# Distances and trace-back of an alignment stage in one block, in pieces and halves of columns, and a first stage without its zero products

## Chip, cores and metric

One Trainium2 chip, 8 cores, one program on each: core `2b + part` holds batch `b` of 4 and in the end writes 256 of its 512 rows; nothing is exchanged between cores. The metric is the device time of one execution in microseconds (us), that of the slowest core.

## What is computed

Two decoder layers on `x` (4 x 512 x 128, float32): causal self-attention, cross-attention on a context of 77 rows, a mixture of experts, four Mamba layers, an alignment of context and `x`, and a ternary feed-forward. The part that the change works on is the alignment of one batch, with `small` the 77 context rows and `large` the 512 normalised rows of `x`:

```python
D = _pairwise_euclidean(small, large)      # 77 x 512, sqrt(max(aa + bb - 2ab, 0))
R = _dtw_cost(D)                           # R[i,j] = D[i,j] + min(R[i-1,j], R[i,j-1], R[i-1,j-1])
i_idx, j_idx, valid = _backtrack(R, T_small, T_large)   # from (76, 511) to (0, 0), argmin of diagonal, up, left
contrib = small[i_idx] * valid[:, None]
expanded = jnp.zeros((T_large, d)).at[j_idx].add(contrib)
...
x = x + _L1_xattn_ref(ctx_1024, _layernorm(x, axis=-1))
```

## The kernel before

The program is a row of stages, each of one or more blocks; in a block every engine has its own list of instructions, and at its end all five meet. SP issues most DMAs. The order on each engine is the order in which the code is written.

**First stage** (`self_attention_inputs`). VectorE clears `a_nothing` (L258) and TensorE multiplies it with itself 18 times (L338, `WARM`, 128x512 bf16) into a bank that nobody reads, from the start and before it waits for anything that is loaded. Then it transposes the normalised `x` (L162), multiplies with the weights of K and its swapped form (L348, L349), with those of Q, and with those of V (L352); each product of 128x512 float32 is two instructions. VectorE turns K (L270, L271, L280), then Q, and takes remainders (L236); ScalarE and POOL (L330) make three bf16 parts of each, DMAs stack them (L199), and the attention's first score products (L429) wait for the last stack.

**Distances** (`distances`). VectorE normalises `x` tile by tile (`dd_xn`), TensorE transposes the four tiles into one bank (L162), ScalarE copies the whole bank (`dd_xnt`, L2004) and then squares it (`dd_sq`, L2005); TensorE waits for both and makes, for each of four pieces of 128 columns, the sum of a ones-product of the squares (L1995) and the product with the context (L1996). VectorE adds the context's squares and clips (`dd_d`, L2025; `dd_safe`, L2028) for all four pieces, ScalarE makes `exp(-0.5 ln)` of each (L2008, L2010), VectorE the rough root of all four (L2032), ScalarE its square (L2013), and VectorE corrects it, piece by piece, in three steps (L2036, L2039, L2042). SP sends each piece as two lanes of 64 columns (L1964) into `d_dist`, after seven memsets of POOL (L1973 to L1980), which wait for the last normalised tile.

**Costs** (`Accumulation`). Eight lanes of 64 columns run one step apart by two rows: 91 steps on VectorE, each a minimum (L2097), a scan along 64 columns (L2111) and a shuffle to the next lane (L2119). A lane starts when its distances are there (steps 0, 2, ..., 14). Finished rows go by DMA from SP to `d_cur` (L2069) and from ScalarE's queue to `d_above` (L2073), three pieces of rows per lane; the block ends when SP has seen all 48 of them landed. VectorE meanwhile copies the core's own half of `x` (L2124, L2126).

**Trace-back** (`trace_back`, a block of its own). VectorE compares neighbours (`db_diag` L2180, `db_leave` L2181, L2182, L2184, all 77x512), POOL makes `db_enter` (L2168), and a scan gives for every cell where its row is left (L2187); a second scan (`db_start`, L2189) runs beside TensorE, which moves the result one row down (L2244, L2245); a predicated copy and a scan (L2193, L2199) follow, twice. The last, `db_whole`, is transposed in four blocks (L2248), copied (L2161), and 25 hops between VectorE and TensorE walk the path (L2207, L2255). The last rows find start and end per context row (L2217, L2225, L2231), four products (L2267) spread the context, and VectorE adds them to the own rows (L2235).

## Time and profile before

| | us |
|---|---|
| median of 3 runs | 630.78 (629.0 to 642.64) |
| profiled execution, its own time | 630.04 |
| its span, first to last instruction, slowest core (5) | 628.2 |
| spans of the cores | 620.9 to 628.2 |
| VectorE busy | 476.6 (76%) |
| TensorE busy | 386.8 (62%) |
| first stage, to the first score product | 25.49 |
| distances, first instruction to first cost row | 501.87 to 517.38 |
| costs | 517.38 to 574.25 |
| trace-back, to the last addition | 576.86 to 608.95 |

The span is what the trace shows; the 1.84 us beyond it lie before the first and after the last recorded instruction. Times in the trace count from the span's start, on core 5. An instruction's row has its start, its duration, and, where its engine had sat idle, how long and what it waited for. "PEld" is TensorE loading weights, "SPq" a DMA that SP issues. The granted clock is 1.00 at the upper of TensorE's two levels (2.4 GHz) and 0.50 at the lower (1.2 GHz).

### The profile page before, as it was taken

The numbers are of one execution on the slowest core, as the hardware profiler recorded it, in microseconds if no ns is written. First come the engines' busy times: TensorE is split into PE (matmuls) and PEld (weight loads), VectorE is DVE, ScalarE is ACT, GpSimd is POOL, SyncE is SP. The second block draws the span as 40 slices with busy tenths as digits, with TensorE's granted clock in tenths as the row PEclk, the third lists the DMA queues.
The fourth block names the chain that finished last, engine by engine and source line by source line (L and its number), as shares of the span: only waits on it lengthen the run. The fifth ranks groups of instructions, "written<-read, shape, count | busy, mean of one in ns | idle before, by whom it ended". The sixth has DMA issues, their size and how long they took to land. (4 is left out here: it accounts for less than half of the span.)

```text
span 628.2 us, 6854 instructions; the slowest of 8 cores (620.9 to 628.2 us)
## 1 busy us (share of the span) xinstructions
PE 386.8 (62%) x1568; PEld 239.2 (38%) x1568; DVE 476.6 (76%) x1241; ACT 309.7 (49%) x695; POOL 280.8 (45%) x165
## 2 busy tenths in 40 slices
PE   7399898595966079676777768787875530000323
PEld 3188687274444044433444353444442220000111
DVE  5588797486580786989788987989799569998555
ACT  1477784243234648586857768585855130000011
POOL 6403600430230287696968688696969010001000
PEclk9699799698897579889978999788888855555555
DMA  4693000000000715226160616215170000000000
GB/s 106 174 282 113 3 2 1 1 1 1 1 0 3 220 48 160 110 53 218 24 246 0 200 71 180 90 66 204 18 252 1 0 4 7 9 7 7 0 1 9
DMA packets 24588, 45.42 MB, mean 72 GB/s; under 512 B 8042, under 2 KB 14307, under 8 KB 24419
## 3 DMA queue, kind: packets, MB, share of 16 engines
q1 hardware_dynamic: 22723, 43.84, 22.3%
q10 hardware_dynamic: 1824, 1.14, 0.9%
q14 instruction: 28, 0.23, 0.1%
q8 instruction: 13, 0.21, 0.1%
HBM read 42.49 MB, written 0.39 MB: 68 GB/s over the span
## 5 line engine op out<-in xcount | busy, mean ns | idle before, releaser
L1639 POOL TENSOR_TENSOR m_read<-m_state,m_c_rep 128x1024 f32<-128x1024 f32 x62 | 144.6, 2351 | 22.7 <-DVE m_state L1609 7.5
L1528 PE MATMUL bank<-m_read,ident 128*128 128x512 f32 x256 | 129.0, 656 | 24.3 <-POOL m_read L1639 24.3
L1560 ACT ACTIVATE bank<-bank,w_a 128x256 f32<-128x256 f32 (+1 forms) x256 | 101.6, 453 | 25.0 <-DVE m_state L1609 16.7
L1582 POOL TENSOR_TENSOR m_inp<-m_u_kept,m_b_rep 128x1024 f32<-128x1024 f32 x32 | 75.1, 2348 | 62.1 <-DMA m_b_rep<-m_rows 29.1
L1609 DVE TENSOR_TENSOR_SCAN m_state<-bank,m_state,m_inp 128x256 f32<-128x256 f32 x128 | 84.9, 729 | 9.6 <-ACT bank L1560 8.7
L1600 DVE TENSOR_TENSOR_SCAN m_state<-bank,m_inp 128x512 f32<-128x512 f32 x64 | 74.4, 1207 | 17.5 <-ACT bank L1560 17.2
L1528 PEld LDWEIGHTS bank<-m_read,ident 128*128 128x128 f32 x256 | 53.1, 215 | 86.5 <-issue 54.7
L562 ACT ACTIVATE s_prob<-bank,s_shift 128x512 f32<-128x512 f32 x64 | 43.9, 687 | 14.7 <-DVE s_shift L486 14.6
L479 DVE TENSOR_REDUCE s_top<-bank 128x1 f32<-128x512 f32 x64 | 43.9, 685 | 6.7 <-PE bank L429 5.8
L2244 PE MATMUL bank<-db_follow,db_below 77*77 77x512 f16 x2 | 1.3, 633 | 72.1 <-DVE db_follow L2187 70.1
L460 PE MATMUL bank<-s_probt,s_vpad 128*128 128x128 f32 x320 | 42.9, 283 | 0.0
L1582 DVE TENSOR_TENSOR m_inp<-bank,m_b_rep 128x1024 f32<-128x1024 f32 x32 | 38.1, 1212 | 5.3 <-ACT m_u_kept L1546 5.3
L460 PEld LDWEIGHTS bank<-s_probt,s_vpad 128*128 128x128 f32 x320 | 40.1, 200 | 0.1
L2161 ACT ACTIVATE db_table<-bank 128x308 f32<-128x308 f32 x1 | 0.4, 427 | 75.0 <-PE bank L2248 75.0
L1701 PE MATMUL bank<-m_h_t,w_taps 128*128 128x256 f32 x128 | 31.8, 404 | 5.2 <-ACT m_h_t L1745 5.2
L2168 POOL TENSOR_TENSOR db_enter<-w_column,db_diag 77x512 f32<-77x512 f32 x1 | 1.6, 1641 | 68.6 <-DVE db_diag L2180 68.6
L2111 DVE TENSOR_TENSOR_SCAN d_cost<-dc_least,d_cost,d_dist 8x64 f32<-8x64 f32 x90 | 30.5, 339 | 0.3
L1701 PEld LDWEIGHTS bank<-m_h_t,w_taps 128*128 128x128 f32 x128 | 25.0, 200 | 11.1 <-ACT m_h_t L1745 7.5
L2244 PEld LDWEIGHTS bank<-db_follow,db_below 77*77 77x77 f16 x2 | 0.3, 140 | 73.3 <-issue 70.4
L150 ACT ACT_TABLE_LOAD x7 | 9.0, 1283 | 37.8 <-PEq L2157 19.9
L442 PE MATMUL bank<-ident,s_prob 128*128 128x128 f32 x160 | 26.0, 296 | 0.5
L1668 PE MATMUL bank<-m_res,ident 128*128 128x128 f32 x32 | 9.5, 392 | 26.5 <-DVE m_xs L1658 26.5
(430 smaller groups left out, 771.1 us busy)
## 6 DMA issues: line engine op xcount, KB each, us to landing
m_b_rep<-m_rows SPq DMA_DIRECT2D x32, 512.0 KB, 8.1
m_c_rep<-m_rows SPq DMA_DIRECT2D x32, 512.0 KB, 10.3
w_taps<-in_mb_conv SPq DMA_DIRECT2D x1, 2048.0 KB
w_in_w<-in_mb_in SPq DMA_DIRECT2D x1, 1024.0 KB
s_k<-kparts SPq DMA_DIRECT2D x6, 128.0 KB, 2.4
w_out_w<-in_mb_out SPq DMA_DIRECT2D x1, 512.0 KB
s_q<-qparts SPq DMA_DIRECT2D x3, 128.0 KB, 2.3
s_q<-qparts ACTq DMA_DIRECT2D x3, 128.0 KB, 3.6
```

Source lines behind the costliest of these rows:

```text
L442: last = pe.transpose(ptb(hh, kb), prob[:, u % 3, hh, kb * P:(kb + 1) * P], chip.ident[:])
L460: last = pe.matmul(bank[:, 6 + qt % 2, 0:P], vpad[:, kb, h * D:(h + 1) * D], probt[:, u % 2, 2 * kb + hh, :], start=(h == 0 and kb == 0), ...
L479: v.tensor_reduce(top[:, n % 2, hh:hh + 1], bank[:, 2 * (n % 2) + hh, :], AX.X, ALU.max)\
L562: a.activation(prob[:, n % 3, hh, :], bank[:, 2 * (n % 2) + hh, :], ACT.Exp, bias=shift[:, n % 2, hh:hh + 1], scale=SCALE, accum_out=total ...
L1528: done = pe.matmul(self.chip.bank[:, SUM, :], self.chip.ident[:], m.read[:, q % READS, n % PAIR].rearrange("p c t -> p (c t)"), start=(n = ...
L1560: last = a.activation(self.half(DECAY + at % DECAYS, c)[:, first:], step_of(m, k)[:, c, first:], ACT.Exp, scale=m.w.a[:, k // CHUNKS, c, n ...
L1582: return eng.tensor_tensor(lanes(m.inp[:, q % INPUTS]), u.unsqueeze(1).broadcast_to([P, PAIR, NCH, CH]), over_channels(m.b_rep, p), ALU.mult)
L1600: v.tensor_tensor_scan(m.state[:, p, run], self.chip.bank[:, DECAY + at % DECAYS, :], m.inp[:, (k * PAIRS + p) % INPUTS, run], 0.0, ALU.mu ...
L1609: last = v.tensor_tensor_scan(m.state[:, p, run], self.half(DECAY + at % DECAYS, c), m.inp[:, (k * PAIRS + p) % INPUTS, run], before, ALU. ...
L1639: return eng.tensor_tensor(m.read[:, q % READS], lanes(m.state[:, p]), over_channels(m.c_rep, p), ALU.mult)
L1701: last = pe.matmul(self.half(WIDE, n), m.w.taps[:, layer, tap, n * P:(n + 1) * P], m.h_t[:, at + tap:at + tap + CH], start=(tap == 0), sto ...
L2111: v.tensor_tensor_scan(cost[0:NC, at + 1, 1:CW + 1], least[:, at % 2, :], dist[0:NC, at, :], cost[0:NC, at + 1, 0:1] if at > 0 else first[ ...
```

## The change

The first stage loses the 18 zero products and the memset of their operand. Distances and trace-back become one block. In the distances every step works on a piece of 128 columns as soon as it is there: four banks take the four transposes, ScalarE copies and squares piece by piece, TensorE waits piece by piece, VectorE's and ScalarE's orders interleave the pieces, and POOL takes over the correction of the last two pieces, in four steps each. POOL's two memsets of `d_dist` no longer wait for the normalised tiles, and the lanes wait for these two only. In the trace-back the path values are awaited in two groups of lanes (`BANDS`: lanes 0 to 5, or 384 columns, and lanes 6 and 7, or 128); the comparisons run per group, `db_enter` on VectorE; scans, products and predicated copies run in two halves of 256 columns, the second half starting from the first one's last column (`carried`). The half scans of `db_start` move behind the last `db_whole` and behind the two `db_picked` instructions; the copies of the own rows move behind `db_reached`.

```diff
-WARM = 18
...
-                v.memset(nothing[:], 0.0).then_inc(nothing_set, 1)
...
-                pe.wait_ge(nothing_set, 1)
-                for _ in range(WARM):
-                    pe.matmul(bank[:, 7, :], nothing[:, 0:P], nothing[:], start=True, stop=True)
...
+BANDS = (range(0, 6), range(6, NC))
+BAND = BANDS[1].start * CW
+HALVES = 2
+HALF = S // HALVES
...
-        trace_back(chip, c, here_cost, above)
+        back = TraceBack(chip, stage, c, here_cost, above, costs)
+        distances(chip, c, root, dist, cost, here_cost, above, dist_here, costs, back)
+TURNED = (0, 5, 6, 7)
...
+                    piece = lane * DPIECES // NC
+                    if piece < 2:
+                        sp.wait_ge(s["dist"], piece + 1)
+                    else:
+                        sp.wait_ge(s["dist_g"], piece - 1)
...
+                for n in range(2, DPIECES):
+                    at = n - 1
+                    g.wait_ge(s["squared"], n + 1)
+                    g.tensor_tensor(err[:, cols(n)], d2[:, cols(n)], err[:, cols(n)], ALU.subtract)\
+                        .then_inc(s["missed_g"], 1)
+                    g.wait_ge(s["missed_g"], at)
+                    g.tensor_tensor(err[:, cols(n)], err[:, cols(n)], inv[:, cols(n)], ALU.mult)\
+                        .then_inc(s["weighted_g"], 1)
+                    g.wait_ge(s["weighted_g"], at)
+                    g.tensor_scalar(err[:, cols(n)], err[:, cols(n)], 0.5, None, ALU.mult).then_inc(s["halved_g"], 1)
+                    g.wait_ge(s["halved_g"], at)
+                    g.tensor_tensor(root[:, cols(n)], root[:, cols(n)], err[:, cols(n)], ALU.add)\
+                        .then_inc(s["dist_g"], 1)
+                back.pool(g)
...
-                feature_major(pe, chip, xn, s["t_done"], ln.ready)
+                for n in range(DPIECES):
+                    pe.wait_ge(ln.ready, n + 1)
+                    pe.transpose(bank[:, TURNED[n], 0:P], xn[:, n, :], chip.ident[:]).then_inc(s["t_done"], 1)
...
+                    pe.wait_ge(s["xnt_ready"], n + 1)
+                    pe.matmul(out, ct[:], xnt[:, cols(n)], start=True, stop=False)
+                    pe.wait_ge(s["sq_ready"], n + 1)
+                    pe.matmul(out, ones[:], sq[:, cols(n)], start=False, stop=True).then_inc(s["prod"], 1)
+                back.tensor(pe)
...
+    def wait_band(self, eng, n):
+
+        eng.wait_ge(self.stored[n], 2 * 16 * len(BANDS[n]) * len(PIECES))
...
+    def follow_half(self, v, n, half, feed):
...
+        initial = 0.0
+        if half:
+            initial = self.carried[:, n:n + 1]
+            v.wait_ge(s["carry"], n + 1)
+        v.tensor_tensor_scan(to, self.leave[:, cols], feed, initial, ALU.max, ALU.min).then_inc(done, 1)
+        if half == 0:
+            v.wait_ge(done, HALVES * n + 1 if n < STRIDE - 1 else 1)
+            v.tensor_copy(self.carried[:, n:n + 1], to[:, HALF - 1:HALF]).then_inc(s["carry"], 1)
...
+        self.costs.wait_band(v, 0)
+        self.turn_off(v, chain, 0, BAND, s["banded"])
+        v.wait_ge(s["banded"], 1)
+        self.follow_half(v, 0, 0, self.enter[:, 0:HALF])
+        self.costs.wait_band(v, 1)
+        self.turn_off(v, chain, BAND, S, s["banded"])
+        v.wait_ge(s["banded"], 2)
+        self.follow_half(v, 0, 1, self.enter[:, HALF:])
+        for n in range(STRIDE - 1):
+            self.choose(v, n, 0)
+            self.choose(v, n, 1)
+        self.starts(v, slice(0, HALF), 0.0)
```

`turn_off` issues the five comparisons of a group (diagonal, minimum, enter, less or equal, times column), `choose` waits for the two half products of TensorE, copies by predicate and calls `follow_half`.

VectorE in the distances of before, from the last piece's clipping on (`dd_d` squared distances, `dd_inv` their inverse root, `d_root` the root, `dd_err` its error):

```order
L2025 TENSOR_SCALAR dd_d<-bank,dd_cc 77x128
L2028 TENSOR_SCALAR dd_safe<-dd_d 77x128
L2032 TENSOR_TENSOR d_root<-dd_d,dd_inv 77x128 x4
L2036 TENSOR_TENSOR dd_err<-dd_d,dd_err 77x128
L2039 TENSOR_TENSOR dd_err<-dd_err,dd_inv 77x128
L2042 SCALAR_TENSOR_TENSOR d_root<-dd_err,d_root 77x128
```

The same place now:

```order
L2057 TENSOR_SCALAR dd_safe<-dd_d 77x128
L2061 TENSOR_TENSOR d_root<-dd_d,dd_inv 77x128
L2054 TENSOR_SCALAR dd_d<-bank,dd_cc 77x128
L2057 TENSOR_SCALAR dd_safe<-dd_d 77x128
L2066 TENSOR_TENSOR dd_err<-dd_d,dd_err 77x128
L2061 TENSOR_TENSOR d_root<-dd_d,dd_inv 77x128
L2071 TENSOR_TENSOR dd_err<-dd_err,dd_inv 77x128
L2054 TENSOR_SCALAR dd_d<-bank,dd_cc 77x128
L2057 TENSOR_SCALAR dd_safe<-dd_d 77x128
L2076 SCALAR_TENSOR_TENSOR d_root<-dd_err,d_root 77x128
```

The clipping, the rough root and the correction of different pieces stand between each other; before, each step ran over all four pieces.

POOL after the normalised tiles, before (two memsets of the costs' edges, `d_above`, `d_cur`, then the next block):

```order
L1979 MEMSET d_above 77x513
L1980 MEMSET d_cur 77x1
L1956 UNCONDITIONAL_BRANCH
L2164 UNCONDITIONAL_BRANCH
L2168 TENSOR_TENSOR db_enter<-w_column,db_diag 77x512
L2169 MEMSET db_below 77x1
L2170 CAST db_below<-ident 77x76
```

And now:

```order
L1985 MEMSET d_above 77x513
L1986 MEMSET d_cur 77x1
L1991 TENSOR_TENSOR dd_err<-dd_d,dd_err 77x128
L1994 TENSOR_TENSOR dd_err<-dd_err,dd_inv 77x128
L1997 TENSOR_SCALAR dd_err<-dd_err 77x128
L1999 TENSOR_TENSOR d_root<-d_root,dd_err 77x128
```

Four instructions on the error and the root of a piece stand behind the memsets, and the same four again for the next piece; `db_enter` is gone.

VectorE at the end of the costs and the start of the trace-back, before:

```order
L2124 COPY own_resid<-x_resid 128x256
L2126 COPY_PREDICATED own_resid<-w_later,x_resid 128x256
L1956 UNCONDITIONAL_BRANCH
L2176 UNCONDITIONAL_BRANCH
L2180 TENSOR_TENSOR db_diag<-d_above 77x512
L2181 TENSOR_TENSOR db_leave<-d_above 77x512
L2182 TENSOR_TENSOR db_leave<-db_leave,d_cur 77x512
L2184 TENSOR_TENSOR db_leave<-w_column,db_leave 77x512
L2187 SCALAR_TENSOR_TENSOR db_follow<-db_leave,db_enter 77x512
L2189 SCALAR_TENSOR_TENSOR db_start<-db_leave 77x512
```

And now:

```order
L2170 SCALAR_TENSOR_TENSOR d_cost<-dc_least,d_cost,d_dist 8x64
L2228 TENSOR_TENSOR db_diag<-d_above 77x384
L2229 TENSOR_TENSOR db_leave<-d_above 77x384
L2231 TENSOR_TENSOR db_enter<-w_column,db_diag 77x384
L2232 TENSOR_TENSOR db_leave<-db_leave,d_cur 77x384
L2233 TENSOR_TENSOR db_leave<-w_column,db_leave 77x384
L2262 SCALAR_TENSOR_TENSOR db_follow<-db_leave,db_enter 77x256
L2265 CAST db_carried<-db_follow 77x1
L2228 TENSOR_TENSOR db_diag<-d_above 77x128
L2229 TENSOR_TENSOR db_leave<-d_above 77x128
L2231 TENSOR_TENSOR db_enter<-w_column,db_diag 77x128
L2232 TENSOR_TENSOR db_leave<-db_leave,d_cur 77x128
```

The copies of `own_resid` are gone from this place, the comparisons come in 384 and 128 columns, and a scan of 256 columns stands between the two groups.

## Rows read from the trace of the kernel before

**Rows 1.** Timeline, first stage: start, duration (us), engine, line, instruction, [idle before <-releaser].

```profile
11.38 1.02 PE L349 MATMUL bank<-a_xnt,a_wk_swap 128*128 128x512 f32 x2
...
12.52 0.69 DVE L270 TENSOR_TENSOR a_pc<-bank,a_cos 128x512 f32<-128x512 f32 x1 [3.23 <-PE bank L349]
...
13.10 1.02 PE L349 MATMUL bank<-a_xnt,a_wq_swap 128*128 128x512 f32 x2
...
14.52 0.68 DVE L270 TENSOR_TENSOR a_pc<-bank,a_cos 128x512 f32<-128x512 f32 x1
...
25.49 1.04 PE L429 MATMUL bank<-s_k,s_q 64*128 64x512 bf16 x4 [2.35 <-DMA s_q<-qparts]
```

**Rows 2.** Timeline of core 5, the zero products and their weight loads.

```profile
1.20 6.15 PE L338 MATMUL bank<-a_nothing 128*128 128x512 bf16 x18 [1.20 <-DVE a_nothing L258]
...
2.03 0.15 PEld L338 LDWEIGHTS bank<-a_nothing 128*128 128x128 bf16 x1 [0.28 <-issue]
...
5.44 1.42 PEld L338 LDWEIGHTS bank<-a_nothing 128*128 128x128 bf16 x7 [0.28 <-issue]
```

**Rows 3.** Timeline of core 0, the zero products.

```profile
1.20 7.02 PE L338 MATMUL bank<-a_nothing 128*128 128x512 bf16 x18 [1.20 <-DVE a_nothing L258]
```

**Rows 4.** Stretch by engine (PE,PEld,DVE,ACT,POOL busy; clock; DMA), then a weight load in it.

```profile
467.00:468.00 1.00, 1.00 (x5) 0.95 (x5) 1.00 (x2) 0.14 (x1) 1.00 (x2) 0.50 0.05 20
...
469.32 0.34 PEld L1528 LDWEIGHTS bank<-m_read,ident 128*128 128x128 f32 x1 [0.52 <-issue]
```

**Rows 5.** Timeline, distances: transposes, first product, VectorE, queue of SP, first cost row.

```profile
505.68 1.25 PE L162 MATMUL bank<-ident,dd_xn 128*128 128x128 f32 x4 [3.41 <-DVE dd_xn L136]
...
508.19 0.68 PE L1995 MATMUL bank<-dd_sq,dd_ones 128*77 128x128 f32 x2 [1.27 <-ACT dd_sq L2005]
...
509.41 0.35 DVE L2025 TENSOR_SCALAR dd_d<-bank,dd_cc 77x128 f32<-77x128 f32 x1 [3.02 <-PE bank L1996]
...
514.07 0.29 DVE L2042 SCALAR_TENSOR_TENSOR d_root<-dd_err,d_root 77x128 f32<-77x128 f32 x1
...
514.45 6.54 SPq L1964 DMA_DIRECT2D d_dist<-d_root  x8
...
517.38 0.34 DVE L2111 TENSOR_TENSOR_SCAN d_cost<-dc_least,dc_first,d_dist 8x64 f32<-8x64 f32 x1
```

**Rows 6.** Groups by line and form, distances: xcount | busy us, mean ns | idle.

```profile
L2008 ACT ACTIVATE dd_log<-dd_safe 77x128 f32<-77x128 f32 x4 | 1.2, 309 | 2.5 <-DVE dd_safe L2028 2.4
...
L2028 DVE TENSOR_SCALAR dd_safe<-dd_d 77x128 f32<-77x128 f32 x4 | 0.9, 223 | 0.1
```

**Rows 7.** Stretch by engine, DMA share and GB/s last, while distances move.

```profile
516.00:516.50 0.50, 0.00 (x0) 0.00 (x0) 0.47 (x3) 0.00 (x0) 0.00 (x0) 0.50 0.17 32
```

**Rows 8.** Groups by line and form of POOL, whole span.

```profile
L1276 POOL TENSOR_TENSOR w_ws<-w_ws 128x128 f32<-128x128 f32 x1 | 0.5, 454 | 0.0
...
L1277 POOL TENSOR_SCALAR w_ws<-w_ws 128x128 f32<-128x128 f32 x1 | 0.5, 528 | 0.1
```

**Rows 9.** Timeline, first stage: POOL and VectorE on the attention's parts.

```profile
17.95 1.15 POOL L330 TENSOR_TENSOR kparts<-a_rest,kparts 128x512 bf16<-128x512 f32 x1 [1.24 <-ACT kparts L307]
...
18.42 1.23 DVE L236 TENSOR_TENSOR a_rest<-a_turned,qparts 128x512 f32<-128x512 f32 x1 [1.22 <-ACT qparts L301]
```

**Rows 10.** Timeline, last cost row to first hop of the trace-back.

```profile
573.91 0.34 DVE L2111 TENSOR_TENSOR_SCAN d_cost<-dc_least,d_cost,d_dist 8x64 f32<-8x64 f32 x1
...
576.86 0.69 DVE L2180 TENSOR_TENSOR db_diag<-d_above 77x512 f32<-77x512 f32 x1 [1.94 <-PEq L1956]
...
577.63 1.64 POOL L2168 TENSOR_TENSOR db_enter<-w_column,db_diag 77x512 f32<-77x512 f32 x1 [68.63 <-DVE db_diag L2180]
...
578.18 1.63 DVE L2182 TENSOR_TENSOR db_leave<-db_leave,d_cur 77x512 f32<-77x512 f32 x1
...
586.86 1.22 DVE L2199 TENSOR_TENSOR_SCAN db_whole<-db_leave,bank 77x512 f32<-77x512 f32 x1
...
589.40 0.17 DVE L2207 SCALAR_TENSOR_TENSOR db_hit<-w_by_row,db_table 128x4 f32<-128x4 f32 x1 [1.32 <-ACT db_table L2161]
```

More of the change, by code:

```diff
@@ L2057, in __init__ @@
         self.least, self.first = sb("least", [NC, 2, CW]), sb("first", [NC, 1])
-        names = ("set", "least", "row", "passed", "stored", "own_set", "own_x")
+        names = ("set", "least", "row", "passed", "own_set", "own_x")
         self.s = {n: chip.sem("dc_" + n) for n in names}
+        self.stored = [chip.sem(f"dc_stored_{n}") for n in range(len(BANDS))]
     def hand_on(self, eng, c, rows, to):
@@ L2066, in hand_on @@
         at = 1 + DELAY * c
+        stored = self.stored[[c in band for band in BANDS].index(True)]
         eng.wait_ge(s["row"], DELAY * c + end)
         if to == "here":
-            eng.dma_start(here_cost[first:end, cols], cost[c:c + 1, at + first:at + end, 1:]).then_inc(s["stored"], 16)
+            eng.dma_start(here_cost[first:end, cols], cost[c:c + 1, at + first:at + end, 1:]).then_inc(stored, 16)
         else:
@@ new lines, in __init__ @@
+        self.leave, self.diag, self.start = sb("leave", [CTX, S]), sb("diag", [CTX, S]), sb("start", [CTX, S])
+        self.enter, self.reached, self.picked = sb("enter", [CTX, S]), sb("reached", [CTX, OWN]), sb("picked", [CTX, S])
+        self.follow = [sb(f"follow{n}", [CTX, S + 1], F16) for n in range(STRIDE - 1)]
+        self.whole = sb("whole", [CTX, S])
+        self.below = sb("below", [CTX, CTX], F16)
+        self.carried = sb("carried", [CTX, STRIDE])
+        self.ones = sb("ones", [P, P], F16)
@@ new lines, in __init__ @@
+        self.table, self.hit = sb("table", [P, CBLOCKS, CTX]), sb("hit", [P, 2, CBLOCKS])
+        self.part, self.end = sb("part", [P, CTX], F16), sb("end", [1, CTX])
+        self.known, self.led = sb("known", [CTX, 1]), sb("led", [CTX, STRIDE - 1])
+        self.endt, self.startt = sb("endt", [CTX, 1]), sb("startt", [CTX, 1])
+        names = ("step", "banded", "followed", "lowered", "chosen", "table_ready",
+                 "table_turned", "table_here", "carry", "set", "end_set", "hop", "found", "end_done", "onpath", "spread",
+                 "pick", "scanned", "led", "ends")
@@ new lines, in __init__, with looked_up, turn_off @@
+        self.s = {n: chip.sem("db_" + n) for n in names}
+        self.stops = range(CTX - 1, -1, -STRIDE)
+        assert self.stops[-1] < STRIDE
+    def looked_up(self, n, half):
+        at = self.chip.bank[0:CTX, 3 + 2 * n + half, :]
+        return at[:, 0:HALF], at[:, HALF:2 * HALF]
+    def turn_off(self, eng, chain, first, end, done):
+        column = self.chip.early.column[0:CTX, first:end]
+        diag, leave, enter = (t[:, first:end] for t in (self.diag, self.leave, self.enter))
+        up, up_left = self.above[:, 1 + first:1 + end], self.above[:, first:end]
+        chain.at += 1
+        eng.tensor_tensor(diag, up_left, up, ALU.is_le).then_inc(chain.done, 1)
+        chain.do(eng.tensor_tensor(leave, up, up_left, ALU.min))
+        chain.at += 1
+        eng.tensor_tensor(enter, column, diag, ALU.subtract).then_inc(chain.done, 1)
+        chain.do(eng.tensor_tensor(leave, leave, self.here_cost[:, first:end], ALU.is_le))
+        eng.tensor_tensor(leave, column, leave, ALU.mult).then_inc(done, 1)
@@ new lines, in scalar, with pool @@
+    def scalar(self, a):
+        s, bank = self.s, self.chip.bank
+        a.wait_ge(s["table_turned"], 1)
+        a.activation(self.table[:].rearrange("p c i -> p (c i)"), bank[:, 1, 0:CBLOCKS * CTX], ACT.Copy)\
+            .then_inc(s["table_here"], 1)
+    def pool(self, g):
+        s, below, chip = self.s, self.below, self.chip
+        g.memset(below[:, 0:1], 0.0).then_inc(s["set"], 1)
+        g.tensor_copy(below[:, 1:CTX], chip.ident[0:CTX, 0:CTX - 1]).then_inc(s["set"], 1)
+        for f in self.follow:
+            g.memset(f[:, 0:1], 0.0).then_inc(s["set"], 1)
+        g.memset(self.ones[:], 1.0).then_inc(s["set"], 1)
+        g.memset(self.end[:], 0.0).then_inc(s["set"], 1)
@@ new lines, in follow_half @@
+    def follow_half(self, v, n, half, feed):
+        s, cols = self.s, slice(half * HALF, (half + 1) * HALF)
+        if n < STRIDE - 1:
+            to, done = self.follow[n][:, 1 + cols.start:1 + cols.stop], s["followed"]
+        else:
+            to, done = self.whole[:, cols], s["table_ready"]
+        initial = 0.0
[6 more added lines that the diff above has]
+            v.tensor_copy(self.carried[:, n:n + 1], to[:, HALF - 1:HALF]).then_inc(s["carry"], 1)
@@ new lines, in starts, with choose @@
+    def starts(self, v, cols, initial):
+        leave = self.leave[:, cols]
+        v.tensor_tensor_scan(self.start[:, cols], leave, leave, initial, ALU.max, ALU.max).then_inc(self.s["scanned"], 1)
+    def choose(self, v, n, half):
+        s, at = self.s, HALVES * n + half + 1
+        v.wait_ge(s["lowered"], at)
+        to_up, to_left = self.looked_up(n, half)
+        v.copy_predicated(to_up, self.diag[:, half * HALF:(half + 1) * HALF].bitcast(U32), to_left)\
+            .then_inc(s["chosen"], 1)
+        v.wait_ge(s["chosen"], at)
+        self.follow_half(v, n + 1, half, to_up)
```

347 lines of the change are left out of this document (164 added, 183 removed).

## The prediction

> **What bounds the kernel now.** I read the cores first: the slowest, core 5, spans 628.2 us, and its execution took 630.04, so 1.84 lie around the span; the median of the runs shown, 630.78, is 0.74 above that execution. All sums below are made against 630.04. No engine is full over the whole span, so each edit has to be priced in its own stage, and the change touches three: the first 26 us, the distances (501.87 to 517.38) and the way from the last cost row to the first hop. The 91 cost steps between (0.63 each, from 517.38 [rows 5] to 573.91 [rows 10] in 90), the 25 hops and everything from 16 to 500 us stay as they are.
>
> In the first stage the reader is to see a single chain [rows 1]: VectorE's start on K at 12.52 waits for TensorE, its start on Q at 14.52 does not (the Q products end at 13.10 + 1.02 = 14.12, seen 0.12 later, so Q has 0.28 to spare), and the first score product at 25.49 waits for the DMA of the parts made from Q. In the distances VectorE waits for TensorE at 509.41, then is busy until the first cost row at 517.38 [rows 5], which waits for no DMA: lane 0 is sent at 514.45, and its 19.2 KB (16 of them in 516.0 to 516.5) are down by about 516.5 [rows 7], 2.05 after the issue. In the trace-back VectorE starts at 576.86, 2.6 after the last cost row (573.91 + 0.34), behind a wait for the last DMA and the meeting of the engines [rows 10], and reaches the first hop at 589.40.
>
> **Term 1, the zero products: about +2.4.** They feed nothing. What they change is the level of TensorE's clock. On core 5 their weight loads follow each other by 0.15 + 0.28 = 0.43 until 5.44, then seven in 1.42 [rows 2]: ten products ran at the lower level, the rest at the upper, and the products of K and Q that follow run at the upper: two instructions in (13.10 - 11.38) / 2 = 0.86, so 0.43 each [rows 1]. At the lower level the same form takes 0.34 + 0.52 = 0.86, in a stretch of granted clock 0.50 [rows 4]. Without zero products TensorE is idle until the transposes, and I take K's four instructions at 0.86: VectorE starts K 4 x 0.43 = 1.7 later, and about 0.1 more for slower transposes. Q's four decide the rest. If they all run at the lower level, Q comes 3.4 + 0.1 - 0.28 = 3.2 later; with one of them 1.7 + 0.43 + 0.1 - 0.28, about 2.0, with three 2.8. The zero products had ten of their 18 at the lower level on core 5 and, by 7.02 for the 18, some 14 on core 0 [rows 3], so the level rises late on a busy TensorE, and I take the middle, 2.4; ends 1.8 (K alone) and 3.2. Nothing behind can take it up: the remainders, the parts, their DMAs and the score products follow from Q one by one. At 25.49 the clock has long fallen again either way, so the attention starts as before.
>
> **Term 2, distances: about -2.1.** TensorE waits no more for both ScalarE passes over 512 columns. The transposes start at 505.68 and take 1.25 [rows 5]; ScalarE has the first piece copied by about 506.5, so the products start when the transposes leave TensorE, which I put at 506.75 (the last 0.2 of the 1.25 is the way out), instead of 508.19. They stay the bound for a while, 0.85 a piece. The first piece reaches VectorE at 506.75 + (509.41 - 508.19) = 507.97. From there the new order is followed with 0.35 for the sum, 0.22 for the clip, 0.31 for each of ScalarE's two [rows 6], 0.29 for a step of the correction [rows 5], and 0.03 to 0.1 between dependent ones: first piece corrected 3.85 later, at 511.8; VectorE's last instruction of the stage done at 512.9, least and first scan possible at 513.4. SP sends lane 0 at 511.9, and by the 2.05 of before it lands at 513.95. So the wait that is late next is that DMA, and the first cost row comes at about 514.0: -3.4.
>
> Lanes 4 to 7 now come from POOL. It starts its third piece at about 512.6 and takes three two-input instructions of 0.454 and one of 0.528 [rows 8], with gaps 2.1 a piece: done at 514.7 and 516.8. Lane 4 is wanted 8 steps after the first row, 514.0 + 8 x 0.63 = about 519.0, and lane 6 at 521.5; sent by 514.98 and 516.9 they land at 517.1 and 519.0, so the costs hide them, with some 2 to spare. But POOL disturbs VectorE: at 18.42 a VectorE instruction with two SBUF inputs took 1.23 while POOL's ran from 17.95 to 19.10, that is, it ended 0.55 behind POOL's [rows 9], and in the trace-back 1.63 at 578.18 against POOL's 577.63 to 579.27, where its like took 0.69 [rows 10]. Each cost step has one such minimum and a scan on two SBUF inputs. Between 514.0 and 516.8 lie five to six POOL instructions; if each holds VectorE up by half of itself this is 1.3, if by all 2.6, if VectorE slips into the gaps 0. I take 1.3: -2.1, ends -3.5 and -0.7.
> The Trainium skill (SBUF — State Buffer, section "SBUF: two separate sides") has a rule that speaks against moving these steps: a VectorE instruction with two SBUF inputs and a GpSimd instruction that reads SBUF exclude each other, and whichever starts first keeps the shared ports to its end. The two rows agree for the plain two-input form, and no row here shows it for the scan; by the rule both forms wait, and the sum is 1.3 later than mine.
>
> **Term 3, trace-back: about -3.5.** Lane 5's last rows are written four steps before the last row, at 574.25 - 4 x 0.63 = 571.7, and land about 2.1 later, at 573.9. So the first group is there when VectorE has done its last scan, and its comparisons start at 574.2 instead of 576.86. Five on 384 columns, 0.55 each between 0.29 for 128 [rows 5] and 0.69 for 512 [rows 10], neighbours without a dependence overlapping by 0.1: 2.7, to 576.9. The scan of 256 columns lies on the line from 0.34 for 64 to 1.22 for 512 [rows 10], at 0.72; with the copy of its last column 577.8. By then the second group is down (574.25 + 2.1 = 576.4); its five take 1.35, to 579.15, and the second half scan ends at 579.9. Four times a predicated copy (0.45) and a scan (0.72), TensorE's half products always a half ahead, and two more column copies: 5.0, to 584.85. From the end of the last scan, 586.86 + 1.22 = 588.08, the transposes, the table and the hop took until 589.40, 1.3 [rows 10]; with two blocks left instead of four I take 1.0: first hop at 585.85, -3.55. It contains the meeting of engines (2.6), POOL's hold on VectorE (0.94) and TensorE's turn, less the price of halving. Ends: -4.2, if POOL's part and the waits go in full, and -2.2, if each of the six half scans keeps three quarters of 1.22. The half scans of `db_start` lie beside the table's copy and beside the last small products; uncovered each costs 0.72. The own rows' copies lie beside the spread products; uncovered under 1.4.
>
> Sum: 2.4 - 2.1 - 3.5 = -3.2, so 630.04 - 3.2 = 626.8 us.
>
> **Rivals.**
> 1. The zero products were no help: 624.4. The level rises within K's products, or the stacks' DMAs pace the start of the attention anyway. For: those DMAs end the wait at 25.49 [rows 1]. Against: they are issued only when the parts exist, and K was waited for.
> 2. Both shared resources bite: POOL holds VectorE in full and all eight products run at the lower level: +3.2 - 0.8 - 3.5 = -1.1, 628.9. For: [rows 9]. Against: VectorE's short instructions also start first at times. The rule of the Trainium skill named above would make the first half of this certain, for scans too.
> 3. Slower: POOL's two pieces come too late for lanes 4 to 7. If an instruction of 77x128 took what its 77x512 took, 1.64 [rows 10], the second piece would be done at 512.6 + 8 x 1.74 = 526.5 and lane 6 down at 528.7 instead of 521.5: +7.2 in the costs, and 2.4 - 3.4 + 7.2 - 3.5 = +2.7, 632.7. It decides from 0.74 per instruction, where lane 6 is wanted as it lands. Against: 0.454 and 0.528 for 128 columns [rows 8].
> 4. The two groups hide nothing, because the DMAs of lanes 0 to 5 still crowd the queues: the start stays near 576.4, +2.2, 629.0. Against: 2.05 per transfer [rows 7] with one pair per 1.24.
>
> **How the numbers follow.** Forecast 0.56, rival 1 0.15, rival 2 0.14, rival 3 0.08, rival 4 0.07. The ends of the terms give 1.8 - 3.5 - 4.2 = -5.9 and 3.2 - 0.7 - 2.2 = +0.3, that is 624.1 to 630.3; with some 1 us between executions (630.04, 630.78, 629.0) and rival 3 nearly reached, 622.8 to 631.8. Two per cent, about what a measurement of this kernel can tell from no change, are 12.6 us; no case comes near. Faster by more 0.02, within 0.95, slower by more 0.03.
>
> **What would show it.** Right: K's start on VectorE near 14.4 and the first score product near 27.9; first cost row near 514 plus 2.4 for the first stage, with longer steps until POOL is done; comparisons of 384 columns right behind the last scan; last cost row to first hop 11.7 instead of 15.2. Wrong: a score product still at 25.5, a cost step that waits for lane 4 or 6, VectorE idle before the first group.

## The result, and the profile after

| | before | after |
|---|---|---|
| first comparison: median of 6 runs each | 630.77 us | 624.64 us, ratio 0.9915 (0.9890 to 0.9939) |
| second comparison, other chip | 631.89 us (24 runs) | 626.82 us (6 runs), ratio 0.9935 (0.9918 to 0.9952) |
| third comparison, other chip | 632.21 us (17 runs) | 627.3 us (13 runs), ratio 0.9944 (0.9921 to 0.9967) |
| profiled execution, span of its slowest core | 630.04 us, 628.2 | 627.18 us, 624.3 (core 7) |

The medians are over all runs; runs in which a few cores took some 10 us longer, as happens with either kernel, are left out of every ratio and of every mean over runs. The three ratios put the change at 3.5 to 5.4 us faster, well within two per cent.

The slowest core is a poor yardstick for edits of 2 us, because the stretch between the first score product and the distances, which the change does not touch, lasts 469.9 to 477.8 us on the eight cores of the kernel before and 470.6 to 477.3 after. So every stretch was read on all eight cores and averaged. "First" runs from the first product of K to the first score product, "distances" from VectorE's first instruction of that block to the first cost row, "costs" from there to the last cost row, "hop" from there to the first hop (starts of instructions, us; kernels named by their experiment below):

| profiled execution, mean of 8 cores | first | middle | distances | costs | hop | end |
|---|---|---|---|---|---|---|
| before | 15.16 | 473.1 | 15.44 | 56.53 | 15.47 | 38.83 |
| after | 17.48 | 473.0 | 12.42 | 57.07 | 12.00 | 38.92 |
| after, once more | 17.32 | 472.3 | 12.43 | 57.06 | 11.99 | 39.12 |
| before, no zero products | 17.19 | 472.6 | 15.40 | 56.53 | 15.45 | 38.83 |
| after, 18 zero products | 15.18 | 473.2 | 12.41 | 57.08 | 11.74 | 38.98 |
| after, 9 zero products | 17.15 | 473.8 | 12.40 | 57.07 | 11.72 | 38.94 |
| after, groups awaited together | 17.49 | 472.6 | 12.39 | 57.08 | 13.94 | 39.16 |
| before, subtraction on VectorE | 15.20 | 472.8 | 15.32 | 56.52 | 15.17 | 39.18 |
| after, corrections on VectorE | 17.18 | 471.6 | 12.78 | 56.52 | 11.62 | 39.13 |
| after, GpSimd's work doubled | 17.15 | 474.7 | 12.43 | 57.78 | 11.92 | 38.91 |
| after, zero products, TensorE kept busy | 15.15 | 472.5 | 11.65 | 57.10 | 11.75 | 38.94 |
| all three edits | 15.36 | 473.6 | 11.99 | 56.51 | 11.60 | 38.92 |

From before to after: +2.32 - 3.02 + 0.54 - 3.47 + 0.09 = -3.54 us.

The first stage after, on core 7 (timeline, selected rows as in all that follow; it answers to [rows 1]):

```profile
9.24 2.04 PE L340 MATMUL bank<-a_xnt,a_wk 128*128 128x512 f32 x2 [0.78 <-ACT a_xnt L291]
12.79 1.91 PE L340 MATMUL bank<-a_xnt,a_wq 128*128 128x512 f32 x2
13.11 0.69 DVE L266 TENSOR_TENSOR a_pc<-bank,a_cos 128x512 f32<-128x512 f32 x1 [5.17 <-PE bank L341]
14.49 1.17 PE L341 MATMUL bank<-a_xnt,a_wq_swap 128*128 128x512 f32 x2
15.70 0.69 DVE L266 TENSOR_TENSOR a_pc<-bank,a_cos 128x512 f32<-128x512 f32 x1 [0.51 <-PE bank L341]
26.78 0.61 PE L421 MATMUL bank<-s_k,s_q 64*128 64x512 bf16 x2 [2.45 <-DMA s_q<-qparts]
```

VectorE starts on K 3.87 behind the first product (2.07 before), and now it waits for Q too. A pair of Q takes 1.91 at the lower level and 1.17 mostly at the upper (1.02 in [rows 1]): two of Q's four ran late, and a third in part. The levels in this stage are read from the spacing of the products: the granted clock of the profile reads 1.00 from the start of the span on this core, also from 9 to 14, where the products follow each other by 0.85 as in [rows 4] at 0.50.

The distances after, core 7 (timeline; it answers to [rows 5]):

```profile
504.07 0.29 DVE L2079 TENSOR_TENSOR dd_csq<-w_c 77x128 f32<-77x128 f32 x1 [0.32 <-PEq L1863]
507.84 1.25 PE L2008 MATMUL bank<-ident,dd_xn 128*128 128x128 f32 x4 [3.41 <-DVE dd_xn L136]
508.88 0.64 PE L2015 MATMUL bank<-dd_xnt,dd_ct 128*77 128x128 f32 x2
510.05 0.35 DVE L2054 TENSOR_SCALAR dd_d<-bank,dd_cc 77x128 f32<-77x128 f32 x1 [1.49 <-PE bank L2017]
513.49 0.28 DVE L2076 SCALAR_TENSOR_TENSOR d_root<-dd_err,d_root 77x128 f32<-77x128 f32 x1
513.86 6.56 SPq L1969 DMA_DIRECT2D d_dist<-d_root  x8
514.60 0.45 POOL L1991 TENSOR_TENSOR dd_err<-dd_d,dd_err 77x128 f32<-77x128 f32 x1 [5.01 <-ACT dd_err L2030]
514.62 0.58 DVE L2061 TENSOR_TENSOR d_root<-dd_d,dd_inv 77x128 f32<-77x128 f32 x1
516.47 0.40 DVE L2170 TENSOR_TENSOR_SCAN d_cost<-dc_least,dc_first,d_dist 8x64 f32<-8x64 f32 x1 [0.82 <-DMA d_dist<-d_root]
517.25 0.56 DVE L2170 TENSOR_TENSOR_SCAN d_cost<-dc_least,d_cost,d_dist 8x64 f32<-8x64 f32 x1
518.21 0.34 DVE L2170 TENSOR_TENSOR_SCAN d_cost<-dc_least,d_cost,d_dist 8x64 f32<-8x64 f32 x1
518.37 0.45 POOL L1999 TENSOR_TENSOR d_root<-d_root,dd_err 77x128 f32<-77x128 f32 x1
```

The first cost row waits 0.82 for lane 0's transfer, 2.61 behind its issue. While GpSimd works, until 518.82, VectorE's first two scans take 0.40 and 0.56 instead of 0.34, the third 0.34. The last rough root (514.62) takes 0.58 beside GpSimd's 0.45, and 0.28 or 0.29 for the other pieces, but GpSimd takes that piece up only at 516.69. No later scan waits for a lane. The DMA share in slices of 0.2 us (columns: us, granted clock, DMA share, GB/s) shows that lane 0's bytes had passed by 515.6:

```profile
515.40:515.60 0.20, 1.00 0.41 82
515.60:515.80 0.20, 1.00 0.02 3
515.80:516.00 0.20, 1.00 0.00 0
```

The trace-back after, core 7 (timeline; it answers to [rows 10]):

```profile
573.55 0.34 DVE L2170 TENSOR_TENSOR_SCAN d_cost<-dc_least,d_cost,d_dist 8x64 f32<-8x64 f32 x1
574.04 0.56 DVE L2228 TENSOR_TENSOR db_diag<-d_above 77x384 f32<-77x384 f32 x1 [0.15 <-DMA d_above<-d_cost]
576.74 0.69 DVE L2262 TENSOR_TENSOR_SCAN db_follow<-db_leave,db_enter 77x256 f16<-77x256 f32 x1
577.54 0.28 DVE L2228 TENSOR_TENSOR db_diag<-d_above 77x128 f32<-77x128 f32 x1
578.90 0.75 DVE L2262 TENSOR_TENSOR_SCAN db_follow<-db_leave,db_carried,db_enter 77x256 f16<-77x256 f32 x1
583.60 0.74 DVE L2262 TENSOR_TENSOR_SCAN db_whole<-db_leave,db_carried,bank 77x256 f32<-77x256 f32 x1
585.41 0.17 DVE L2308 SCALAR_TENSOR_TENSOR db_hit<-w_by_row,db_table 128x4 f32<-128x4 f32 x1 [0.49 <-ACT db_table L2238]
```

VectorE's gap between last cost row and comparisons has shrunk to 0.15 (0.15 to 0.51 on the eight cores), the second group (577.54) is there when it is wanted, and the hop follows the last scan start by 11.86.

### The profile page after: what moved, and what is told of

It is laid out like the page before. It is cut to its first block and busy times, and to the rows that moved or that the text cites. A ratio compares the mean times of both kernels' runs of the same rounds, so it can differ in the third digit from the quotient of the medians.

```text
span 624.3 us, 6845 instructions; the slowest of 8 cores (617.7 to 624.3 us)
## 1 busy us (share of the span) xinstructions
PE 387.4 (62%) x1554; PEld 242.4 (39%) x1554; DVE 475.8 (76%) x1249; ACT 310.5 (50%) x701; POOL 282.4 (45%) x172
## 5 line engine op out<-in xcount | busy, mean ns | idle before, releaser
L1520 PE MATMUL bank<-m_read,ident 128*128 128x512 f32 x256 | 127.2, 648 | 22.0 <-POOL m_read L1631 22.0
L2351 PE MATMUL bank<-db_follow,db_below 77*77 77x256 f16 x4 | 1.7, 428 | 67.6 <-DVE db_follow L2262 67.6
L1700 PE MATMUL bank<-m_h_t,w_in_w 128*128 128x256 f32 x32 | 13.9, 578 | 23.4 <-ACT m_xs L1743 23.4
```

What stands on the lines that cost most here:

```text
L1520: done = pe.matmul(self.chip.bank[:, SUM, :], self.chip.ident[:], m.read[:, q % READS, n % PAIR].rearrange("p c t -> p (c t)"), start=(n = ...
L1700: last = pe.matmul(self.half(WIDE, c), m.w.in_w[:, layer, DI + c * P:DI + (c + 1) * P], m.h_t[:, PAD + at:PAD + at + CH], start=True, stop ...
```

## Experiments

**1. Zero products out of the kernel before.**

```diff
-                for _ in range(WARM):
-                    pe.matmul(bank[:, 7, :], nothing[:, 0:P], nothing[:], start=True, stop=True)
```

> The kernel before with one edit: the 18 zero products, their zeroed tile and its semaphore are gone. They feed nothing, so the output is the same. Theory A (the zero products keep TensorE's products of K and Q short and do nothing else): the stretch from the first product of K and Q to the first score product goes from 15.2 us (mean of the eight cores of the kernel before) to about 17.5, all other stretches stay, and the time rises by 2.3 against the kernel before: ratio 1.0037. Theory B (the extra 2 us that the changed kernel has gained beyond the sum of its three stretches come from the missing zero products, because TensorE is granted more later on): the same 17.5 in the first stretch, but the stretch from the first score product to the distances is about 2 us shorter than the 473.1 of the kernel before, the mean granted clock is above 0.800, and the time stays: ratio 1.000. Theory C (rival 1, the zero products are no help): first stretch 15.2, ratio 1.000.

Measured: first stage 17.19 (+2.03), every other touched stretch as before; ratio 1.0017 (1.0000 to 1.0035), that is 0 to +2.2 us. Core 5 (timeline), K's first product and VectorE's starts on K and Q:

```profile
9.41 2.05 PE L342 MATMUL bank<-a_xnt,a_wk 128*128 128x512 f32 x2 [0.78 <-ACT a_xnt L292]
13.28 0.69 DVE L267 TENSOR_TENSOR a_pc<-bank,a_cos 128x512 f32<-128x512 f32 x1 [5.17 <-PE bank L343]
15.81 0.69 DVE L267 TENSOR_TENSOR a_pc<-bank,a_cos 128x512 f32<-128x512 f32 x1 [0.45 <-PE bank L343]
```

The stretch decides for A on the mechanism and against C. B's two signs did not come (middle stretch 472.6 instead of 473.1, granted clock 0.79 on the mean of the cores), but the time leaves room for a part of it (below).

**2. The changed kernel once more, and a third time.**

> The changed kernel once more, without an edit, so that the other kernels stand beside it on one chip. Theory A (the difference of the medians, 6.1 us, is 3.5 us of real gain and the rest is which core's middle stretch happens to be the longest, since that stretch varies by 7 us between cores in either kernel): the spans of the cores, averaged over cores and runs, lie 3 to 4 us under those of the kernel before, and the ratio of the times comes out anywhere from 0.990 to 0.9955. Theory B (the change saves about 2 us somewhere outside its three stretches): the ratio again near 0.9915 or below, and the stretch from the first score product to the distances is shorter than 473.1 on the mean of eight cores by about 2.

> The changed kernel without an edit, beside the version with the three edits. Theory A: ratio to the kernel before between 0.9915 and 0.9945, first stage 17.4, distances 12.4, cost rows 57.1, last cost row to first hop 12.0. Rival (the 6.1 us of the first comparison were the real gain): 0.990 or below.

Measured: 0.9935 (0.9918 to 0.9952) and 0.9944 (0.9921 to 0.9967). The touched stretches came out the same within 0.2, but for the first stage of the third comparison, 17.15. So the 6.1 us of the first medians were partly luck. But spans averaged over eight cores and the runs are 625.1 before (18 runs) and 620.5 after (6), on the third chip 624.7 (9) and 620.2 (10): -4.6 and -4.5, where the stretches of the profiles give -3.5. Neither theory holds whole: some 1 us lies outside the three stretches.

**3. Zero products back in the changed kernel, 18 and 9.**

```diff
+WARM = 18
...
+                for _ in range(WARM):
+                    pe.matmul(bank[:, 7, :], nothing[:, 0:P], nothing[:], start=True, stop=True)
```

> The changed kernel with the 18 zero products put back (tile, semaphore and products as in the kernel before). Theory A: the first stretch is back at 15.2 us, the other stretches stay as in the changed kernel, and the time is 2.3 us under that of the changed kernel run beside it: near 622. Theory B (they cost about 2 us later): first stretch 15.2, the stretch from the first score product to the distances some 2 us longer, time as the changed kernel. Theory C (rival 1): first stretch stays at 17.5, no difference.

> The changed kernel with 9 instead of 18 zero products put back in the first stage. Theory A (the level rose behind the tenth zero product on the core shown before, so nine end before it rises, and TensorE is idle again until the transposes): the products of K run at the lower level, first stage between 16.8 and 17.8 as without any. Rival (any early work counts and brings the rise forward): first stage near 15.2 to 16.

Measured with 18: first stage 15.18, ratio 0.9898 (0.9880 to 0.9915) beside 0.9935 for the changed kernel on the same chip. With 9 (a single run): first stage 17.15, as with none. Core 7 with 18 (timeline), the products of K and Q:

```profile
10.01 1.10 PE L346 MATMUL bank<-a_xnt,a_wk 128*128 128x512 f32 x2 [0.78 <-ACT a_xnt L294]
11.80 1.02 PE L346 MATMUL bank<-a_xnt,a_wq 128*128 128x512 f32 x2
12.08 0.69 DVE L269 TENSOR_TENSOR a_pc<-bank,a_cos 128x512 f32<-128x512 f32 x1 [3.23 <-PE bank L347]
```

VectorE is on K 2.07 behind the first product again, as in [rows 1]. Rival 1 falls. With 9 the expectation had the level rise only after they end. On five cores they took 4.02, all at the lower level, and fit that; on cores 2, 5 and 7 they took 3.55 to 3.75, so the level had risen by then and was gone again before it was needed: K's first pair took 2.05 there too, and on core 2 the granted clock reads 0.50 from 8 to 14.

Averaged over cores and runs, though, the span falls by 1.6 (620.5 to 618.9) where the stretches say 2.1 and 0.3, and in experiment 1 it rises by 1.2 where the stretch says 2.0: as if the kernel without zero products got some 0.8 back elsewhere, about the 1 us missing in experiment 2. The middle stretch does not show it (473.0 on the mean of five profiles with 18 zero products, 472.8 of six without, single means 471.6 to 474.7), nor does the stretch ahead of the first product of K (9.6 to 9.9 with, 9.7 to 10.0 without). This stays open.

**4. Both groups of path values awaited at once.**

```diff
         self.costs.wait_band(v, 0)
+        self.costs.wait_band(v, 1)
...
-        self.costs.wait_band(v, 1)
```

> The changed kernel with the wait for the second group of path values moved up behind the wait for the first, so that VectorE starts its comparisons when all are there. Theory A (most of the gain in the trace-back is that the first group's comparisons run while the last transfers are under way): the comparisons of 384 columns start near 576.4 on the changed kernel's time line instead of 574.0, the way from the last cost row to the first hop goes from 12.0 us to 14.3, and the time rises by 2.3. Rival (the groups hide nothing that matters, the gain is the joined block and GpSimd's share moved to VectorE): 12.0 stays within 0.5, and the time stays within 0.5.

Measured: 13.94 instead of 12.00, ratio 0.9971 (0.9953 to 0.9989) beside 0.9935. Core 3 (timeline):

```profile
571.40 0.34 DVE L2170 TENSOR_TENSOR_SCAN d_cost<-dc_least,d_cost,d_dist 8x64 f32<-8x64 f32 x1
573.98 0.56 DVE L2228 TENSOR_TENSOR db_diag<-d_above 77x384 f32<-77x384 f32 x1 [2.24 <-DMA d_above<-d_cost]
```

The wait is back, 2.24 of it. So 1.94 of the 3.47 gained in the trace-back come from the two groups, and rival 4 falls. Even so the comparisons start 2.56 behind the last scan start on the mean of the cores, against 2.92 in the kernel before: what the meeting of the engines cost beyond the wait for the last transfer is at most 0.36.

**5. GpSimd's subtraction moved to VectorE, in the kernel before.**

```diff
-                g.tensor_tensor(enter[:], column[0:CTX, :], diag[:], ALU.subtract).then_inc(s["enters"], 1)
...
+                v.tensor_tensor(enter[:], column[0:CTX, :], diag[:], ALU.subtract).then_inc(s["enters"], 1)
```

> The kernel before with one edit in the trace-back: the subtraction that GpSimd does on 77x512 (1.64 us, beside which VectorE's third comparison takes 1.63 instead of 0.69) is done by VectorE. Theory A (GpSimd's instruction holds VectorE up by 0.94): VectorE has one more instruction of 0.69, overlapped by 0.1 with its neighbour, and gets 0.94 back: last cost row to first hop 15.1 instead of 15.47. Rival (the 1.63 has another reason, such as its input that has just been transferred): 15.47 + 0.6 = 16.1.

Measured: 15.17 instead of 15.47 in one run, too few for a ratio. Core 0 (timeline):

```profile
575.53 0.69 DVE L2181 TENSOR_TENSOR db_enter<-w_column,db_diag 77x512 f32<-77x512 f32 x1
576.14 0.68 DVE L2182 TENSOR_TENSOR db_leave<-db_leave,d_cur 77x512 f32<-77x512 f32 x1
```

The comparison that took 1.63 beside GpSimd [rows 10] takes 0.68 without it: the hold of 0.94 was real, though only 0.30 of it is gained, since VectorE now does the subtraction itself.

**6. Corrections of the third and fourth piece on VectorE.**

```diff
                 rough(3)
+                miss(2)
+                weight(2)
+                miss(3)
+                mend(2)
+                weight(3)
+                mend(3)
```

(and GpSimd's eight instructions removed; every lane waits for VectorE's pieces)

> The changed kernel with the correction of the third and fourth piece of columns done by VectorE (six more instructions of about 0.29 us behind the last rough root) and none by GpSimd. Theory A (GpSimd's eight instructions hold VectorE's cost steps up by 0.54 us, and lane 0's transfer, not VectorE, sets the first cost row): the stretch of the cost rows goes back from 57.07 to 56.53; the distances get longer by less than the six instructions take, since VectorE sat idle behind its last one for the transfer: 13.2 instead of 12.4; sum +0.3 against the changed kernel. Rival (the longer cost steps come from the transfers of lanes 1 to 7 or from the new order, not from GpSimd): 57.07 stays, sum +0.8.

Measured: costs 56.52, distances 12.78, hop 11.62; ratio 0.9913 (0.9880 to 0.9946). Core 3 (timeline), the last correction and the first two cost rows:

```profile
509.13 0.29 DVE L2060 SCALAR_TENSOR_TENSOR d_root<-dd_err,d_root 77x128 f32<-77x128 f32 x1
509.91 0.34 DVE L2160 TENSOR_TENSOR_SCAN d_cost<-dc_least,dc_first,d_dist 8x64 f32<-8x64 f32 x1
510.53 0.34 DVE L2160 TENSOR_TENSOR_SCAN d_cost<-dc_least,d_cost,d_dist 8x64 f32<-8x64 f32 x1
```

The whole 0.54 goes with GpSimd, so it was GpSimd's. The first row waits for no DMA any more: VectorE itself is late, but by 0.36 only, since six instructions filled a wait. Moving the pieces to GpSimd gained nothing (0.36 in the distances, less 0.54 in the costs, is a loss of 0.18).

**7. GpSimd's work doubled.**

```diff
+                    g.tensor_tensor(spare[:, 4 * (n - 2) + k, :], d2[:, cols(n)], inv[:, cols(n)], ALU.mult)
```

(once ahead of each of the eight)

> The changed kernel with one more GpSimd product of 77x128 ahead of each of the eight correction instructions, written to a spare tile that nothing reads. GpSimd then ends the third piece at about 518.8 and the fourth at 523.0 on the changed kernel's time line (516.7 and 518.8 before). Theory A (what VectorE loses is in proportion to GpSimd's instructions beside it, and rival 3's point is near 0.9 us an instruction here): the loss in the cost rows doubles, from 0.54 to 1.1, and lane 6, wanted at 525.1, lands at about 525.7, which adds 0.6: stretch of the cost rows 58.2 instead of 57.07. Rival, full exclusion (each cost step's two instructions of two inputs wait for a whole GpSimd instruction of 0.45 to 0.53): the loss is 0.45 for each of the 16, some 7 us in all, cost rows above 62. Rival, no hold at all by GpSimd: 57.07 plus the wait for lane 6 alone.

Measured: costs 57.78; ratio 0.9929 (0.9910 to 0.9947). Core 3 (timeline):

```profile
515.63 0.39 DVE L2178 TENSOR_TENSOR_SCAN d_cost<-dc_least,dc_first,d_dist 8x64 f32<-8x64 f32 x1 [0.91 <-DMA d_dist<-d_root]
516.31 0.64 DVE L2178 TENSOR_TENSOR_SCAN d_cost<-dc_least,d_cost,d_dist 8x64 f32<-8x64 f32 x1
516.36 0.44 POOL L1990 TENSOR_TENSOR dd_spare<-dd_d,dd_inv 77x128 f32<-77x128 f32 x1
516.77 0.44 POOL L2007 TENSOR_TENSOR d_root<-d_root,dd_err 77x128 f32<-77x128 f32 x1
517.39 0.39 DVE L2178 TENSOR_TENSOR_SCAN d_cost<-dc_least,d_cost,d_dist 8x64 f32<-8x64 f32 x1
520.16 0.44 POOL L2007 TENSOR_TENSOR d_root<-d_root,dd_err 77x128 f32<-77x128 f32 x1
```

The loss against 56.53 is 1.25, with eleven GpSimd instructions beside cost steps, 0.11 each; in the changed kernel 0.54 with between four and five, 0.12 each. So it grows with their number, and full exclusion (above 62) is out. My 0.6 for lane 6 did not come: GpSimd was done at 520.60, some 1.5 earlier than expected, because the added products followed 0.41 apart. Rival 3's lateness was therefore never produced, and its price is untested.

**8. TensorE kept busy ahead of the distances as well.**

```diff
+                for _ in range(WARM_OUT):
+                    pe.matmul(chip.bank[:, 3, 2 * P:3 * P], chip.ident[:], chip.ident[:], start=True, stop=True)
```

(18 in the block ahead, 10 more ahead of the transposes; with the 18 zero products back)

> The changed kernel with the 18 zero products of the first stage put back, and products that nothing reads (128x128 of the identity, float32) in two more places: 18 in the block ahead of the distances, where TensorE has nothing to do for 4.7 us, and 10 in the distances ahead of the transposes. Theory A (the granted clock of 0.50 in the distances makes the first products late, and a busy TensorE keeps 1.00): the first product follows its transposes as before, the sum of a piece's two products takes 0.43 instead of 0.85, VectorE's first piece is 0.5 to 0.7 us earlier, and so is the first cost row: distances 11.8 instead of 12.4. Rival (the level falls all the same, and the added products run at 0.43 each and delay the transposes): distances 13 or more. In both cases the first stage is at 15.2.

Measured: distances 11.65, first stage 15.15; ratio 0.9889 (0.9864 to 0.9914). Core 3 (timeline):

```profile
503.71 1.10 PE L2024 MATMUL bank<-ident,dd_xn 128*128 128x128 f32 x4 [1.25 <-DVE dd_xn L136]
504.65 0.38 PE L2031 MATMUL bank<-dd_xnt,dd_ct 128*77 128x128 f32 x2
504.86 0.38 PE L2033 MATMUL bank<-dd_sq,dd_ones 128*77 128x128 f32 x2
505.36 0.35 DVE L2070 TENSOR_SCALAR dd_d<-bank,dd_cc 77x128 f32<-77x128 f32 x1 [0.93 <-PE bank L2033]
```

A piece's two products now follow the previous piece's by 0.43 instead of 0.86, and VectorE starts 0.71 behind the first product instead of 1.17. The granted clock reads 1.00 here through the products, where it read 0.50 on core 7 of the changed kernel: the lower level cost the distances 0.76.

**9. All three edits together, twice.**

> The changed kernel with three edits of earlier runs together: the 18 zero products of the first stage put back, the unread products ahead of the distances (18 and 10), and the correction of the third and fourth piece on VectorE. Theory A (each edit acts in its own stretch and they add up): first stage 15.2 (17.4 in the changed kernel), distances about 12.0 (12.4: 0.75 less for the clock, 0.36 more for VectorE's six instructions), cost rows 56.5 (57.07), last cost row to first hop 11.6 to 11.8 (12.0); in all 3.6 us under the changed kernel, and a ratio to the kernel before near 0.987 to 0.989. Rival (in the distances VectorE's six instructions become the bound once the products are early, so that the clock gives nothing back there): distances 12.8, all else the same, 0.8 us less gained.

> The version with all three edits once more, since the runs of the kernel before beside the last one lay 10 us apart, and this time beside the changed kernel. Theory A (the edits add up in their own stretches): 3.6 us under the changed kernel beside it, within the 1.5 us that the middle stretch gives or takes; ratio to the kernel before near 0.988. Rival (the middle stretch gives it back): no difference to the changed kernel.

Measured: first stage, distances, costs and hop sum to 95.46 and 95.32, against 98.97 in the changed kernel and 102.60 in the kernel before: -3.5 and -3.65, as the edits alone had given. In time the first comparison gave 0.9913 (0.9860 to 0.9966), too wide to tell it from the changed kernel, and the second, with two runs, none. By stretches this version is the best; by time 0.9889 (0.9864 to 0.9914) of experiment 8 is the lowest shown.

## Why the prediction was nearly right

The forecast was -3.2 us against 630.04 (0.9949); the stretches give -3.54 (0.9944), the three comparisons 0.9915 to 0.9944, and 626.8 lies between the medians 624.64 and 627.3. That the sum came so near is partly luck: term 2 lost 0.38 in one step and got 0.76 back in another. For the block of the distances 2.16 is taken off a time of after (504.07 - 501.91, VectorE's first instruction there), to compare it with the prediction's.

- **Term 1, +2.4: measured +2.32**, cores from +1.7 to +2.6. K costs 1.80 (I had 1.8). For Q the middle, two of four at the lower level, is about what core 7 shows; it was chosen between two ends, not worked out. The first score product follows later in full. Experiments 1 and 3 show that the zero products are the cause, in both directions. Not foreseen: about 1 us of the gain in mean span that no stretch explains, which may hang on the same products.
- **Term 2, -2.1: measured -2.48** (-3.02 and +0.54), from two mis-sized steps that partly cancel. TensorE's and VectorE's chain came out close: products at 506.72 (506.75), first piece corrected at 511.61 (511.8), GpSimd's pieces done at 514.57 and 516.66 (514.7 and 516.8), and the wait late next was lane 0's DMA, as said. The step that failed first is **"by the 2.05 of before it lands at 513.95"**: I read the landing off the moment when the bytes had passed [rows 7]. In slices of 0.2 they had passed 1.75 after the issue in the kernel before (by 516.2) and 1.74 in the changed one, and there VectorE was let go at 2.61. That put the first cost row at 514.31 instead of 514.0. The second is **"I take 1.3"** for GpSimd's hold: the cost steps lost 0.54, shown by experiments 6 and 7. I had let each instruction hold VectorE by half of itself, about 0.23; it was 0.11 to 0.12.
- **The rule of the Trainium skill** (SBUF — State Buffer, section "SBUF: two separate sides"), exclusion for a whole instruction, agrees here for the long plain form: without GpSimd's 1.64 the comparison took 0.68 instead of 1.63 (experiment 5). For cost steps on 8x64 the measurement differs, and it decides: a scan begun 0.05 ahead of a GpSimd instruction took 0.64 instead of 0.34, one begun behind another 0.39, and the loss was 0.11 an instruction, not 0.45. The sum "1.3 later" that it gave is refuted; it would have put the costs near 59, and 57.07 was measured.
- **Term 3, -3.5: measured -3.47.** Against the last scan start, the first half scan's copy ended at 4.07 (I had 3.9), the second half scan at 6.10 (6.0), the last at 10.79 (10.94), the hop started at 11.86 (11.94). The comparisons began 0.49 behind the last scan start instead of 0.29: the first group was not quite there, and VectorE waited 0.15 to 0.51. It is the step of term 2 again: lane 5's last rows were sent at 571.43 and let VectorE go at 574.04, 2.61 later where I had 2.1. Experiment 4 puts 1.94 on the two groups; the other 1.5 are the meeting of engines (at most 0.36 by experiment 4; the 2.6 that I put under this name are mostly the wait for the transfers), GpSimd's hold (net 0.30 by experiment 5) and the scan of `db_start` taken off the way, less the price of halving, not told apart.
- **Rivals.** 1 fell by experiments 1 and 3, 4 by experiment 4. Of 2, neither half came: the hold was smaller, and no core lost as much as eight late products would cost (17.92 at most, against 15.16 + 3.2). 3 did not come: no scan waited for lanes 4 to 7, even with GpSimd's work doubled.
- **The signs.** On core 5 of before the first product of K starts at 10.45, so K's start at 14.4 and the score product at 27.9 are 3.95 and 17.45 behind it; core 7 shows 3.87 and 17.54. Of the signs of being wrong one came, in small: VectorE did sit idle before the first group.
- **The ends.** By their own working term 2 ends at -3.4 and -0.8 (not -3.5 and -0.7), and term 3 at -2.4 (not -2.2); the range hardly moves.

## What to carry to other kernels

Price an edit in its own stretch and read the result there on every core: where an untouched stretch varies by 8 us between cores, the slowest core's time adds luck to an edit worth 3. A DMA's landing is the moment the waiting engine moves, not the moment its bytes have passed. Products that only keep TensorE's clock up pay if they run until the level has risen and it stays up until it is needed: nine here were worth nothing, eighteen 2.1 us in the first stage, and 28 more ahead of the distances another 0.76 there.

## What was not expected

Between the last bytes of lane 0 (515.6) and the scan that waits for them (516.47) lie 0.87 us. The Trainium skill (DMA: Bandwidth & Descriptors, section "Anatomy of one DMA — SWDGE (gpsimd) path") says, of transfers that GpSimd issues, that the semaphore is raised only when the last byte's write is confirmed and that this makes up most of some 2 us; here SyncE issues, and the part behind the last byte is a third of 2.61; no run shows what fills it.

Zero products are no guarantee. On core 1 of the version with all three edits the level rose after the seventh, earlier than on core 0, and was gone again within the products of K (weight loads of the timeline; a load of 0.34 and 0.52 idle, 0.86 between starts, is the lower level, 0.19 and 0.24 the upper; the granted clock of this core reads 0.50 from 11 to 14):

```profile
3.74 2.33 PEld L336 LDWEIGHTS bank<-a_nothing 128*128 128x128 bf16 x11 [0.28 <-issue]
8.38 0.84 PEld L162 LDWEIGHTS bank<-ident,a_xn 128*128 128x128 f32 x4 [2.31 <-issue]
11.54 0.34 PEld L347 LDWEIGHTS bank<-a_xnt,a_wk_swap 128*128 128x128 f32 x1 [0.52 <-issue]
13.24 0.34 PEld L346 LDWEIGHTS bank<-a_xnt,a_wq 128*128 128x128 f32 x1 [0.52 <-issue]
14.97 0.19 PEld L350 LDWEIGHTS bank<-a_wv,a_xnt 128*128 128x128 f32 x1 [0.24 <-issue]
```

Its weight loads paused for 2.31 ahead of the transposes (2.00 on core 0, where the level held). Its first stage took 16.40 instead of 15.2.

The way to the hop was 11.6 to 11.75 on the mean in the versions where the first group's transfer was there in time on most cores and 11.9 to 12.0 where VectorE waited 0.15 to 0.51 for it. With 18 or 9 zero products alone 0.19 of this is the place of one pause: one of the 91 cost steps takes 0.81 instead of 0.62. In the changed kernel it is the one behind the 36th scan; with the zero products back it is the one behind the 87th, after the send of lane 5's last rows, which are then sent 2.31 instead of 2.12 ahead of the last scan. In the version with all three edits they are sent 2.12 ahead and are there in time all the same, so the rest was not found out.
